# The score maxima of a local-attention loop, written to SBUF or to PSUM

### Which function is being tuned?

```python
xn = _layernorm(x)
s = _L0_attn_ref(xn, ...)             # h = exp(A*delta)*h + B*u ; y = sum(C*h) + D*u
g = _silu(_L0_ffn_ref(xn, ...))       # two layers of the code below
x = x + s * g
...                                   # second block
# _L0_ffn_ref, one layer: 8 heads of 64, windows of 64 tokens
h = shift_token(x)
q, k, v = split(h @ wqkv)
q = l2norm(q) * qs ; k = l2norm(k) * ksc
q, k = rotary_xpos(q, k)
sim = where(mask, -max, (8 * q) @ k.T)   # keys: own window and the one before
o = softmax(sim) @ v
x = x + o @ wo
...                                   # layernorm, gated gelu
```

### What was edited?

`mx`, an SBUF tile, is gone. The maxima are written to columns 0 to 7 of bank 1 and read from there by the product with q's norm. VectorE waits for `norm_k` of the next tile ahead of the first maxima, and TensorE waits for both products of a tile ahead of the transposes of the next k. Two ScalarE instructions that load a table name `negmax` as their output.

```diff
@@ -180,7 +180,6 @@
             names = " ".join(f"d{i}" for i in range(len(shape)))
             return a.rearrange(f"p ({names}) -> p {names}", **{f"d{i}": s for i, s in enumerate(shape)})
 
-        mx = wk(HEADS)
         negmax = wk(HEADS)
         rowsum = wk(HEADS)
         rinv = wk(HEADS)
@@ -1058,7 +1057,7 @@
 
                 it_first = act.snap(l * NB)
 
-                act.activation(mx[:, 0:1], pow_half[:, 0:1], ACT.Gelu)
+                act.activation(negmax[:, 0:1], pow_half[:, 0:1], ACT.Gelu)
                 copy_normed(it_first, 0)
                 with act.Fori(0, NB - 1) as b:
                     ffn(b, act.snap(l * NB + b), True)
@@ -1320,9 +1319,9 @@
                         dve.wait_ge(rnorm_done.sem, rnorm_done.at(it, 2 * m + 2))
                         qn = rnorm[:, m % 2, HEADS:2 * HEADS].rearrange("p (r e) -> p e r", e=2)
                         c = slice(PAIRS * eo, PAIRS * (eo + 1))
-                        dve.tensor_reduce(mx[:, c], bank[4 + eo][:, :].rearrange("p (r k) -> p r k", k=KEYS), AX.X, ALU.max).then_inc(max_done.sem, 1)
+                        dve.tensor_reduce(bank[1][:, c], bank[4 + eo][:, :].rearrange("p (r k) -> p r k", k=KEYS), AX.X, ALU.max).then_inc(max_done.sem, 1)
                         dve.wait_ge(max_done.sem, max_done.at(it, 2 * m + eo + 1))
-                        dve.scalar_tensor_tensor(out=negmax[:, c], in0=mx[:, c], scalar=-1.0, in1=qn[:, eo], op0=ALU.mult, op1=ALU.mult).then_inc(negmax_done.sem, 1)
+                        dve.scalar_tensor_tensor(out=negmax[:, c], in0=bank[1][:, c], scalar=-1.0, in1=qn[:, eo], op0=ALU.mult, op1=ALU.mult).then_inc(negmax_done.sem, 1)
 
                     def scan_in(s):
                         dve.wait_ge(scan_b_filled.sem, scan_b_filled.at(it, s + 1))
@@ -1357,6 +1356,8 @@
                             norm_k(it, m + 1)
                         if behind:
                             invert_sums(it, m - 1)
+                        if ahead:
+                            dve.wait_ge(k_normed.sem, k_normed.at(it, m + 2))
                         maxima(m, 0)
                         scan_out(2 * m)
                         if behind:
@@ -1825,6 +1826,8 @@
 
                     t, done = ((rot_q, q_rotated), (rot_k, k_rotated))[w]
                     pe.wait_ge(done.sem, done.at(it, m + 1))
+                    if w:
+                        pe.wait_ge(negmax_done.sem, negmax_done.at(it, 2 * m))
                     for r in range(PAIRS):
                         ins = pe.transpose(bank[w][:, r * P:(r + 1) * P], t[:, 0, r * P:(r + 1) * P], ident[:])
                     ins.then_inc(qkT_filled.sem, 1)
```

### What did one profiled run look like?

How to read it: one execution, slowest core, us unless ns; L and a number is a source line. 1 busy time by engine, 2 the same in 40 slices (tenths; PEclk the granted TensorE clock), 3 DMA queues, 4 the chain that set the end, 5 groups by cost and what they waited for, 6 DMA issues and landing times. The chain is left out here.

```text
span 1652.3 us, 32419 instructions
## 1 busy us (share of the span) xinstructions
PE 1479.9 (90%) x10076; PEld 894.6 (54%) x10076; DVE 1300.5 (79%) x2727; ACT 876.2 (53%) x2103; POOL 964.0 (58%) x1003
## 2 busy tenths in 40 slices
PE   2489999999979959999999997989999999899995
PEld 1245556556553325655565553454555566676764
DVE  4669999999975539999999995655576668889864
ACT  1457777777762237777777773233334343444543
POOL 3369898998961049989989982133233353544410
PEclk9789999999998979999999998979999999999998
DMA  4001100101010010110100115000000000000001
GB/s 133 6 20 31 23 22 22 29 19 29 23 34 29 0 34 17 30 29 19 29 22 17 28 24 158 0 1 1 0 0 0 1 1 1 1 1 0 0 1 51
DMA packets 35682, 36.59 MB, mean 22 GB/s; under 512 B 6207, under 2 KB 25750, under 8 KB 35606
## 3 DMA queue, kind: packets, MB, share of 16 engines
q1 hardware_dynamic: 35606, 35.64, 8.5%
HBM read 14.66 MB, written 2.10 MB: 10 GB/s over the span
## 5 line engine op out<-in xcount | busy, mean ns | idle before, releaser
L1007 ACT ACTIVATE scratch<-bank,big,scratch 128x128 f32<-128x128 f32 x512 | 233.8, 477 | 62.8 <-DVE big L1325 62.8
L712 POOL TENSOR_TENSOR scratch<-scratch,pow_half 128x8 f32<-128x8 f32 x128 | 212.1, 1657 | 11.9 <-POOL scratch L708 2.6
L962 ACT ACTIVATE scratch<-bank 128x512 f32<-128x512 f32 x192 | 117.1, 610 | 170.2 <-PE bank L1822 116.8
L745 POOL TENSOR_TENSOR big<-big 128x512 f32 (+1 forms) x128 | 164.1, 1282 | 8.8 <-DVE big L1343 8.4
L1817 PE MATMUL bank<-scratch 128*128 128x512 f32 x256 | 143.1, 643 | 29.1 <-DMA scratch<-big 16.9
L1336 DVE TENSOR_TENSOR_SCAN big<-big,bank 128x512 f32<-128x512 f32 x128 | 155.2, 1212 | 2.3
L1172 ACT ACTIVATE scratch<-bank,scratch 128x512 f32<-128x512 f32 x128 | 82.0, 685 | 135.4 <-PE bank L2182 114.0
L2182 PEld LDWEIGHTS bank<-scratch 128*128 128x128 f32 x1024 | 123.9, 194 | 29.5 <-issue 23.1
L1878 PE MATMUL bank<-big,scratch 128*128 (+1 forms) x256 | 132.5, 599 | 0.0
L1927 PE MATMUL bank<-big,scratch 128*128 (+1 forms) x256 | 131.4, 595 | 0.3 <-DVE big L1343 0.3
L2182 PE MATMUL bank<-scratch 128*128 128x128 f32 x1024 | 125.4, 278 | 5.1 <-DVE rot_raw L1700 3.2
(11 more groups left out here) (252 smaller groups left out, 3423.4 us busy)
## 6 DMA issues: line engine op xcount, KB each, us to landing
scratch<-scratch SPq DMA_DIRECT2D x112, 128.0 KB, 2.3
big<-in_L_attn_x SPq DMA_DIRECT2D x16, 256.0 KB, 4.5
scratch<-in_L_attn_W SPq DMA_DIRECT2D x4, 512.0 KB
scratch<-big SPq DMA_DIRECT2D x16, 128.0 KB, 2.3
out<-scratch SPq DMA_DIRECT2D x4, 512.0 KB, 3.2
scratch<-big SPq DMA_DIRECT2D x16, 127.8 KB, 2.3
scratch<-in_L_ffn_wqkv SPq DMA_DIRECT2D x2, 768.0 KB
scratch<-in_L_attn_h_w SPq DMA_DIRECT2D x4, 256.0 KB
```

The costliest lines, as they stand in the source:

```text
L712: pool.tensor_tensor(rnorm[:, m % 2, h8], sumsq_c[:, h8], pow_half[:, 0:HEADS], ALU.pow).then_inc(rnorm_done.sem, 1)
L745: pool.tensor_tensor(batch(y_all, b), batch(y_all, b), ch[:, s % 2], ALU.add).then_inc(y_added.sem, 1)
L962: ins = act.activation(out_ap, in_ap, ACT.Copy)
L1007: ins = act.activation(probs[:, eo, r], bank[4 + eo][:, r * KEYS:(r + 1) * KEYS], ACT.Exp, scale=rnorm[:, m % 2, HEADS + h:HEADS + h + 1], ...
```

### What were the times without the change?

| | before |
|---|---|
| median of 3 runs | 1652.91 us (1652.26 to 1655.29) |
| the profiled execution, its own time | 1654.01 us |
| its span in the profile | 1652.3 us |
| busy over the span | PE 90%, DVE 79%, POOL 58%, ACT 53%, PEld 54% |
| busy in the loop, 300 to 400 us | PE 97.3%, DVE 95.7%, POOL 89.5%, ACT 73.9% |
| granted TensorE clock there | 1.00 |
| L1323, reduction for the maxima | x128, 87.5 us, 683 ns each |
| L1343, product of the scan with one operand in PSUM | x128, 95.4 us, 745 ns each |

### Did it help?

Change in run time: -2.7%.

| | before | after |
|---|---|---|
| median of 4 runs | 1652.81 us (1652.26 to 1655.29) | 1608.44 us (1606.72 to 1613.72) |
| ratio after to before, 95% interval | | 0.9734 (0.971 to 0.9759) |
| span of the profiled execution | 1652.3 us | 1606.9 us |
| the product with q's norm, 128 times | 166 to 731 ns, median 651 | 160 to 164 ns, median 161 |
| start of the last of these products | 996.3 us | 952.2 us |

The kernel is 44.4 us faster. The last of the 128 products starts 44.1 us earlier, so all but 1.3 us of the 45.4 us between the two profiled spans comes off ahead of it, in the attention loops.

The account below looks back on a forecast made before the run. TensorE was taken as the tighter bound, ahead of GpSimd (at most 0.79 us a round): 64 rounds x 0.6 us = 38 us off, giving 1615 us, range 1601 to 1634 us.

Parts of the forecast that it names:

- 0.17 to 0.2 us: Product of the maxima with q's norm, attention loop: expected time with one operand in PSUM, against a median of 651 ns.
- two signs in the trace of before: Products with q's norm: shortest took 166 ns; long ones end at 309.04 and 311.58, GpSimd's instructions at 309.01 and 311.56.
- taken to be met when they are reached: New waits: norm_k is issued ahead of the maxima on the same engine; transposes of k wait for GpSimd longer.
- 2 x 0.47 = 0.94 us a round: VectorE's path in each attention round: time taken off by freeing both products; not all of it reaches the end.
- GpSimd's own work, 11.58 us a round: Attention round of 12.37 us less GpSimd's 0.79 us wait for VectorE; at most 0.79 us comes off, 50 us in all.
- 0.6 us a round, or 38 us: TensorE, the tighter bound: estimated gain per attention round from its idle time and the release of o's transposes, 64 rounds.
- the 0.50 us: TensorE's round: 0.34 us recorded idle, behind a matmul shown as 1.02 us where such matmuls start 0.86 us apart.
- 0.1 us for the transposes of o: TensorE's round: release of o's transposes, which wait for VectorE; included in the estimated 0.6 us without a separate figure.

### Why was the prediction right, and where it was off?

The prediction was 1615 us, the measured time is 1608.44 us (0.9734 of before, 0.971 to 0.9759).

**The cause.** VectorE's product of the scores' maxima with q's norm has 128x4 elements and took 651 ns by the median, because with both inputs in SBUF it was held until the GpSimd instruction under way had ended. It is the only VectorE instruction of the loop's rounds whose inputs are two SBUF tensors; all others with two inputs read one of them from PSUM. With one input in PSUM it takes 161 ns. This was forecast (0.17 to 0.2 us) from two signs in the trace of before: the shortest of the products took 166 ns, and the long ones ended within 0.03 us of the end of a GpSimd instruction. The runs bear it out from both sides. With the maxima left in SBUF and the other operand in PSUM the product took 158 ns and the kernel 1611.06 us, so it is not the reading back of the maxima that was slow. With two of GpSimd's instructions cut into halves and nothing changed on VectorE the product's mean fell from 643 to 427 ns and the kernel took 0.9852 of before (0.9836 to 0.9869). The Trainium skill, "SBUF — State Buffer", section "Who interferes with whom", says that a VectorE instruction with two SBUF inputs contends with a GpSimd instruction that reads SBUF, since its second input comes through a shared read interface. The trace agrees: the product took 651 ns with two SBUF inputs, held behind two instructions of k's rotation that read SBUF (L722 and L726), and 161 ns with one.

**The new waits.** VectorE's wait ahead of the maxima and TensorE's ahead of the transposes of k were taken to be met when they are reached. In cost that is right: with the waits alone the kernel took 1.0003 of before (0.9993 to 1.0013). In the traces, for the round that starts near 300 us, it is right for TensorE's wait only after the change, where the second product ends at 311.32 and GpSimd's sum of k at 311.93. With the waits alone the product is held to the end of that sum, and TensorE's two waits, for the product and for the sum, end together (312.28 and 312.26).

**What VectorE's path loses.** The prediction put this at 2 x 0.47 = 0.94 us a round. As a sum it holds (2 x 0.49 us), but it leaves out what the end of a hold is tied to, and a forecast made from it for half of the change failed: 1624 us for the kernel with only the first product of a round reading PSUM, where 1653.69 us was measured (ratio 1.000, 0.9988 to 1.0012). VectorE came to the second product earlier, was held until the end of the same GpSimd sum, and the second product grew to 998 ns in the mean.

The timeline of before shows why. From the start of the sum of q (301.21) to the end of the sum of k (L726, 311.56) GpSimd works 10.35 us without a wait for VectorE; from there VectorE needs until 313.58 to let the next sum of q start, 2.02 us. The two add up to the whole round of 12.37 us, and the first product is in neither of them. With the second product free, the first hold takes that place: 7.80 us of GpSimd from 301.21 to the end of its product L722 (309.01), then 4.57 us of VectorE less the 0.49 us of the second product, together 11.88 us; 11.82 us was measured, and the kernel with only the second product reading PSUM took 1622.27 us, 0.981 of before (0.9792 to 0.9827). So of the 44 us the second product brings 32 by itself, and the first brings the other 12 only once nothing holds VectorE behind it. That this did no harm to the forecast is luck: the change takes both holds away at once, and then TensorE and not this sum bounds the gain.

**What of it reaches the end.** The prediction bounded the gain by GpSimd's own work, 11.58 us a round, and by TensorE, whose share it estimated at 0.6 us a round, or 38 us. That term was too low: 44.4 / 64 = 0.69 us a round in the mean of all 64, and 12.32 - 11.61 = 0.71 us in the rounds between 300 and 375 us. In one round, from the transposes of q to the next ones, TensorE went from 12.36 us (302.54 to 314.90) to 11.59 us (303.27 to 314.86), 0.77 us; that round of before is one of the longer ones (the five lie between 12.27 and 12.38 us). The 0.77 us is made up of 0.50 us between the projection of k and the transposes of q (1.36 us apart before, 0.86 after), 0.17 us ahead of the transposes of o, the attention's output (1.03 us behind the scan's matmul before, 0.86 after), and about 0.1 us where the next block follows a block of transposes at 0.44 us and not at 0.50 and 0.49. The prediction had the 0.50 us (0.34 us of recorded idle time, and 0.16 us by which the matmul ahead of it is shown too long) and left 0.1 us for the transposes of o, with no working. That part, with the blocks that follow transposes, measured 0.27 us in this round.

**What bounds the loop now.** By the profile TensorE is busy 100% of 300 to 400 us at a granted clock of 1.00, and GpSimd 95.5%, with 0.15 us or nothing of waiting for VectorE in a round. VectorE is out of it: with both products left out altogether the kernel took 0.9728 of before (0.9711 to 0.9744), the same as with them (0.9734). So what VectorE lost beyond the 0.7 us a round became waiting: in one round it waits 0.41 and 0.22 us for TensorE, where it waited 0.30 us before. Whether TensorE or GpSimd would be the next to give way was not tried; their rounds lie within 0.1 us of each other (11.59 us, and 11.66 less 0.15 us of waiting).

### What carries over to other kernels?

A tiny VectorE instruction with a long mean and a short minimum (here 643 and 166 ns) is worth a look at what GpSimd does at its end: if both end together, one operand in PSUM frees it, and shorter GpSimd instructions shorten the hold. Such a hold acted here as a barrier: time won ahead of it was lost in it, so the last hold in a chain must go first, and an experiment with half of a change can show nothing although the whole change works. To see what a hold costs, follow the engine that ends it: here GpSimd's work up to the end of the hold and VectorE's work behind it made up the round. A dead range of a bank that was already there cost two waits, and these took no time that could be measured.

### What did the runs show of the hardware?

- A product of four elements per partition with a time of its own of 0.16 us took up to 1.22 us (998 ns in the mean) where it started early in a GpSimd instruction of 1.27 us; this was the kernel with only the first product of a round reading PSUM. The cost of such a collision comes from what is left of GpSimd's instruction and not from the length of VectorE's.
- The hold ends with the single GpSimd instruction: between the two halves of a sum cut in two, issued back to back, VectorE got its turn (0.69 us, started 0.07 us behind the start of a half of 0.73 us).
- Reading four elements per partition from PSUM was no slower than from SBUF: 161 ns with the maxima in PSUM, 158 ns with the other operand there, 166 ns for the shortest with both in SBUF.
- The reductions of the scores (128x512 to 128x4) grew a little with PSUM as their target, from a median of 677 ns to 691 ns.
